# Layer 0's start by halves: loads, norm and split, two DMA queues, and a later place for the values' bias

## The diff under test

- x and ctx are loaded in halves, w0 as its first four blocks (queries and keys) and the rest. The order is x, constants, ctx, w0, second constants, second half of x, of ctx, rest of w0, then the tables.
- The norm of the first half runs to its end before the second half is centred. The second half's squares go to another buffer (h1T).
- ACT casts the first query half right behind the first key half. The first query parts are stored from ACT's DMA queue, all others from SP's.
- The first maxima are turned one pair earlier (n = -3 for -2). PE then heats, waits for the values' bias, clears the output banks and does the first subtraction there, before the scores of pairs 4 and 5; it heats only in the first three pairs.
- The values' bias moves on DVE from ahead of the first maxima to behind those of pair 3.

```diff
         loads = {
-            "x": [(xT[:, :], a["xT"])],
+            "x": [(xT[:, 0:HALF], a["xT"][:, 0:HALF])],
+            "x1": [(xT[:, HALF:], a["xT"][:, HALF:])],
...
-            "ctx": [(ctxT[:, :], a["ctxT"])],
+            "ctx": [(ctxT[:, 0:HALF], a["ctxT"][:, 0:HALF])],
+            "ctx1": [(ctxT[:, HALF:], a["ctxT"][:, HALF:])],
...
-            "w0": [(w0[:, :, :], a["w0"])],
+            "w0": [(w0[:, 0:4, :], a["w0"][:, 0:4, :])],
+            "w0r": [(w0[:, 4:, :], a["w0"][:, 4:, :])],
...
-        FIRST_TURNS = {-2: 0, **{4 * G - 1: G for G in range(1, GROUPS)}}
+        FIRST_TURNS = {-3: 0, **{4 * G - 1: G for G in range(1, GROUPS)}}
 
         def a0_pe(pe):
-            clear_outputs(pe)
             for n in range(-AHEAD, PAIRS + 5):
-                if n == 0:
-
-                    pe.wait_ge(made, 3)
-                    a0_less_max(pe, n)
                 if n + AHEAD < PAIRS:
                     a0_score(pe, n + AHEAD)
-                if n < 0:
-                    heat(5, 2)
+                if n < -3:
+                    heat(7, 2)
                 if 0 < n < PAIRS:
                     a0_less_max(pe, n)
                 if 2 <= n < PAIRS + 2:
                     a0_weigh(pe, n - 2)
                 if n in FIRST_TURNS:
                     a0_turn_maxima(pe, FIRST_TURNS[n])
+                if n == -3:
+
+                    heat(7, 3)
+                    pe.wait_ge(v0d, 2)
+                    pe.wait_ge(made, 3)
+                    clear_outputs(pe)
+                    a0_less_max(pe, 0)
...
         def a0_dve(v):
...
                     maxima(n + AHEAD)
                 if n in FIRST_TURNS:
                     G = FIRST_TURNS[n]
+                    if G == 0:
+
+                        bias_values()
                     v.wait_ge(a0["turned"], G + 1)
...
         def l0_attn_pe(pe):
+            first, second = l0_norms()
             pe.wait_ge(lit, 1)
-            glow(11)
-            n = Norm(0, xT)
-            norm_center(pe, n, x_ready(0))
+            glow(9)
+            norm_center(pe, first, x_ready(0))
             glow(2)
-            norm_vary(pe, n)
+            norm_vary(pe, first)
             glow(2)
-            norm_widen(pe, n)
-            keys(0)(pe)
+            norm_widen(pe, first)
+            pe.wait_ge(ld["ctx"], 16)
+            pe.wait_ge(ld["w0"], 16)
+            l0_project(pe, 0, 1)
             norm_ready(0)(pe, 0)
             l0_project(pe, 0, 0)
-            keys(1)(pe)
+
+            norm_center(pe, second, lambda eng, i: x_ready(0)(eng, 1))
+            pe.wait_ge(ld["ctx1"], 16)
+            l0_project(pe, 1, 1)
+            norm_vary(pe, second)
+            norm_widen(pe, second)
             norm_ready(0)(pe, 1)
             l0_project(pe, 1, 0)
...
         def l0_attn_dve(v):
...
-            norm_dve(v, 0, xT, hT, None)
+            first, second = l0_norms()
+            norm_copy(v, first)
+            norm_invert(v, first)
+            norm_scale(v, first, hT, None)
             v.wait_ge(ld["c2"], 16)
             rope_products(v, 0, 1)
             tt = nc.vector.tensor_tensor
             rope_products(v, 0, 0)
             rope_sum(v, tt, 0, 0)
+            norm_copy(v, second)
+            part_rest(v, tt, 0, 0)
+            norm_invert(v, second)
             rope_products(v, 1, 1, (0,))
-            part_rest(v, tt, 0, 0)
+            part_last(v, tt, 0, 0)
+            norm_scale(v, second, hT, None)
             rope_products(v, 1, 1, (1,))
-            part_last(v, tt, 0, 0)
             rope_products(v, 1, 0)
...
         def l0_attn_act(act):
             act.wait_ge(made, 1)
-            norm_act(act, 0, xT, x_ready(0), following=ACT.Exp)
-            part_act(act)
+            first, second = l0_norms()
+            warm(act, ACT.Sqrt)
+            norm_square(act, first, None)
+            norm_root(act, first)
+            part_cast(act, 0, 1, 0)
+            part_cast(act, 0, 0, 0)
+            norm_square(act, second, None)
+            part_cast(act, 0, 1, 1)
+            norm_root(act, second)
+            part_cast(act, 0, 0, 1)
+            keep(act, 0, 0)
+            warm(act, ACT.Exp)
+            for x, k in ((1, 0), (0, 0), (1, 1), (0, 1)):
+                part_cast(act, 1, x, k)
...
-            load("x", "c", "ctx", "w0", "c2", "t")
+            load("x", "c", "ctx", "w0", "c2", "x1", "ctx1", "w0r", "t")
```

More of the change, by code:

```diff
@@ L223, in build @@
         d_sb = probT[:, 1, :, :]
-        ld = {k: sem("ld_" + k) for k in ("x", "c", "ctx", "w0", "c2", "t", "m0", "w1", "e1", "w2", "f2", "w3", "m3", "r3", "out")}
+        ld = {k: sem("ld_" + k) for k in ("x", "c", "ctx", "w0", "c2", "x1", "ctx1", "w0r", "t", "m0", "w1", "e1", "w2", "f2", "w3", "m3", "r3", "out")}
         ld["e1a"] = ld["e1b"] = ld["e1"]
@@ L298, in build, with __init__ @@
         class Norm:
-            def __init__(self, k, src, has_mean=True, bank=0):
+            def __init__(self, k, src, has_mean=True, bank=0, only=None):
                 self.src, self.has_mean = src, has_mean
@@ L304, in __init__ @@
                 self.sq, self.xc, self.std, self.rstd, self.bank = sq, xc, std, rstd, bank
+                self.turns = list(enumerate(self.chunks)) if only is None else [(only, self.chunks[only])]
             def wait(self, eng, step, i):
@@ L309, in norm_center @@
         def norm_center(pe, n, wait_src):
-            for i, (lo, hi) in enumerate(n.chunks):
+            for i, (lo, hi) in n.turns:
                 if n.has_mean:
@@ L333, in norm_vary @@
         def norm_vary(pe, n):
-            for i, chunk in enumerate(n.chunks):
+            for i, chunk in n.turns:
                 n.wait(pe, "squared", i)
@@ L433, in wait @@
                 if k == 0:
-                    eng.wait_ge(ld["x"], 16)
+                    eng.wait_ge(ld[("x", "x1")[i]], 16)
                     eng.wait_ge(ld["c"], 16)
@@ L634, in build, with part_cast @@
         CUT, REST, DONE, KEPT = (("cut", "kcut"), ("rest", "krest"), ("done", "kdone"), ("kept", "kkept"))
[L636 to L643, removed]
+        def part_cast(act, i, x, k):
+            if k == 0:
+                act.wait_ge(l0_summed[x], i + 1)
+                nc.scalar.copy(parts[:, i, x, 0, :], (q_all, k_all)[x][:, half(i)]).then_inc(part[CUT[x]], 1)
+            else:
+                act.wait_ge(part[REST[x]], i + 1)
+                nc.scalar.copy(parts[:, i, x, 1, :], sq[:, half(x)]).then_inc(part[CUT[x]], 1)
         def rope_products(v, i, x, ws=(0, 1)):
@@ L696, in l0_attn_pool, with keep @@
             nc.gpsimd.tensor_copy(causalb[:, :], causal[:, :]).then_inc(made, 1)
-        def part_sp(sp):
[L700 to L706, removed]
+        def keep(eng, b, x):
+            i, cols_ = b // 2, slice(S * (b % 2), S * (b % 2) + S)
+            eng.wait_ge(part[DONE[x]], i + 1)
+            for s0, s1, k in SLOT_PARTS:
+                src = (parts[:, i, x, 0:s1 - s0, cols_] if x == 0 else
+                       parts[:, i, x, k:k + 1, cols_].broadcast_to([P, s1 - s0, S]))
+                eng.dma_start(qkscratch[b, x, s0:s1].rearrange("s f n -> f s n"), src).then_inc(part[KEPT[x]], 16)
+        def part_sp(sp):
             def land(b, x):
@@ L715, in part_sp @@
                 for x in (1, 0):
-                    keep(b, x)
+                    if (b, x) != (0, 0):
+                        keep(sp, b, x)
                 if b >= 2:
@@ L866, in a0_dve, with bias_values @@
         def a0_dve(v):
+            def bias_values():
+                v.wait_ge(ld["t"], 16 * len(loads["t"]))
+                v.wait_ge(v0, 1)
+                for i in range(2):
+                    bias = bv[:, 0:1, :].broadcast_to([P, 4, D])
+                    nc.vector.tensor_tensor(v9[:, 4 * i:4 * i + 4, :, 0:HD], ps[:, 4 + i, :].rearrange("p (t h d) -> p t h d", t=4, h=H),
+                                            bias.rearrange("p t (h d) -> p t h d", h=H), ALU.add).then_inc(v0d, 1)
             def maxima(p):
@@ L945, in l0_project, with l0_norms @@
                                  start=True, stop=True).then_inc(l0_projected[x], 1)
+        def l0_norms():
+            first, second = (Norm(0, xT, only=i) for i in range(2))
+            second.sq = h1T
+            return first, second
         def l0_attn_pe(pe):
[L948 to L954, removed]
+            first, second = l0_norms()
             pe.wait_ge(lit, 1)
-            glow(11)
-            n = Norm(0, xT)
-            norm_center(pe, n, x_ready(0))
+            glow(9)
+            norm_center(pe, first, x_ready(0))
             glow(2)
-            norm_vary(pe, n)
+            norm_vary(pe, first)
             glow(2)
-            norm_widen(pe, n)
-            keys(0)(pe)
+            norm_widen(pe, first)
+            pe.wait_ge(ld["ctx"], 16)
+            pe.wait_ge(ld["w0"], 16)
+            l0_project(pe, 0, 1)
             norm_ready(0)(pe, 0)
             l0_project(pe, 0, 0)
-            keys(1)(pe)
```

(5 more changed lines are left out.)

## The program it belongs to

```python
x = x + jnp.tanh(g_xattn[0]) * _L0_xattn_ref(_layernorm(x, axis=-1), ctx_1024, ctx_1024, ...)

def _layernorm(x, axis=-1, eps=1e-05):
    m = jnp.mean(x, axis=axis, keepdims=True)
    v = jnp.var(x, axis=axis, keepdims=True)
    return (x - m) / jnp.sqrt(v + eps)

def _L0_xattn_ref(query, key, value, Wq, bq, Wk, bk, Wv, bv, Wo, bo):
    ...
    q = proj(query, Wq, bq)
    k = proj(key, Wk, bk)
    v = proj(value, Wv, bv)
    cos, sin = rope_tables(S, Hd)
    q = q * cos + rotate_half(q) * sin
    k = k * cos + rotate_half(k) * sin
    attn = jnp.einsum('bhqd,bhkd->bhqk', q, k) * scale
    attn_w = jax.nn.softmax(attn, axis=-1)
    out = jnp.einsum('bhqk,bhkd->bhqd', attn_w, v)
    out = jnp.einsum('bsd,ed->bse', out, Wo) + bo
    return out
```

## Where the time went without the edit

| what | value |
|---|---|
| time, median of 3 runs | 695.22 us (694.88 to 699.07) |
| the profiled execution: its time | 690.75 us |
| its span, slowest core | 689.0 us (cores 680.3 to 689.0) |
| PE / DVE / ACT / GpSimd busy | 89% / 58% / 46% / 12% |
| layer 0's first landing from scratch, first scores | 31.3 us |
| DMA rate in 2.2 to 7.9 us, per slice | 284, 347, 294, 228, 314 GB/s |
| first matmul of the norm, PE | 5.66 us |

### Profiler output for the unedited kernel

The page is one execution under the profiler, slowest core; times in us unless marked ns, Lnnn a source line. Parts: engine busy times, 40 slices in busy tenths (PEclk is TensorE's granted clock), DMA queues, the critical chain, the costliest instruction groups (busy, mean ns, idle before and its releaser), DMA issues.

```text
span 689.0 us, 16689 instructions; the slowest of 8 cores (680.3 to 689.0 us)
## 1 busy us (share of the span) xinstructions
PE 614.1 (89%) x7033; PEld 417.7 (61%) x7033; DVE 398.8 (58%) x771; ACT 320.0 (46%) x966; POOL 80.2 (12%) x116
## 2 busy tenths in 40 slices
PE   9489999999999799999979998899978869998777
PEld 4146666444545567767657776768965537776536
DVE  4598734555533667676488889554154664433744
ACT  3246664222323867764587776431313623432441
POOL 3311110000001000010001001010006003320100
PEclk9799999999999999999999999989986999998999
DMA  7788606000201100000200000060031040005000
GB/s 202 187 192 245 210 3 244 2 0 0 104 0 35 30 2 1 2 2 2 62 1 2 2 2 2 3 244 2 1 117 33 0 126 19 4 4 184 1 1 5
DMA packets 34938, 39.24 MB, mean 57 GB/s; under 512 B 14256, under 2 KB 32560, under 8 KB 33968
## 3 DMA queue, kind: packets, MB, share of 16 engines
q1 hardware_dynamic: 34864, 38.17, 18.6%
HBM read 31.28 MB, written 4.78 MB: 52 GB/s over the span
## 4 chain that ended last, share of the span: by engine, by line
PE 73%; DVE 14%; ACT 5%; issue 4%; DMA 2%; POOL 1%; SPq 0%; DVEq 0%; ACTq 0%; POOLq 0%
PE ps L1368 7%; PE ps L1397 5%; PE ps L1352 4%; PE ps L1408 4%; PE ps L1168 4%; PE ps L1180 4%; PE ps L1169 4%; PE ps L380 2%; PE ps L806 2%; PE ps L313 2%; PE ps L2073 2%; PE ps L337 2%; PE ps L1717 2%; PE ps L1379 2%; PE ps L1696 2%
## 5 line engine op out<-in xcount | busy, mean ns | idle before, releaser
L1471 DVE TENSOR_REDUCE negmax<-ps 128x4 f32<-128x1024 f32 (+1 forms) x64 | 69.5, 1087 | 46.2 <-PE ps L1368 45.8
L1445 ACT ACTIVATE prob<-ps,negmax 128x256 f32<-128x256 f32 (+1 forms) x176 | 76.9, 460 | 24.0 <-DVE negmax L1471 23.9
L1197 ACT ACTIVATE prob<-ps 128x512 f32<-128x512 f32 (+1 forms) x36 | 19.8, 549 | 68.0 <-PE ps L1132 44.6
L1207 DVE TENSOR_TENSOR prob<-prob,ps 128x512 f32<-128x512 f32 (+1 forms) x36 | 22.6, 628 | 46.3 <-ACT prob L1197 46.1
L873 DVE TENSOR_REDUCE km<-ps 128x2 f32<-128x512 f32 x64 | 40.9, 686 | 9.7 <-PE ps L766 8.9
L380 PE MATMUL ps<-identb 128*128 128x512 bf16 x132 | 43.2, 446 | 0.0
L1517 POOL COPY probT<-rsum 128x1024 f32<-128x1024 f32 x16 | 16.7, 1041 | 201.5 <-DVE rsum L1503 201.5
L1445 ACT ACTIVATE km<-ps,negmax 128x256 f32<-128x256 f32 (+1 forms) x80 | 35.0, 463 | 10.2 <-DVE negmax L1471 10.1
L1445 ACT ACTIVATION_READ_ACCUMULATOR prob<-ps,negmax 128x1 f32 x176 | 38.2, 217 | 0.0
L1180 PE MATMUL ps<-prob,mA 128*128 128x512 f32 (+1 forms) x88 | 34.5, 489 | 3.3 <-DVE prob L1212 2.4
L1168 PE MATMUL ps<-hT,mA 128*128 128x512 f32 (+1 forms) x88 | 36.0, 491 | 1.0 <-DVE km L1108 0.6
(11 more groups left out here) (376 smaller groups left out, 1269.4 us busy)
## 6 DMA issues: line engine op xcount, KB each, us to landing
arena<-in_e SPq DMA_DIRECT2D x2, 4096.0 KB, 13.4
arena<-qkscratch SPq DMA_DIRECT2D x16, 256.0 KB, 4.9
qkscratch<-arena SPq DMA_DIRECT2D x16, 192.0 KB, 4.7
mA<-in_m SPq DMA_DIRECT2D x1, 3072.0 KB, 12.0
w<-in_w SPq DMA_DIRECT2D x1, 2240.0 KB, 18.4
mA<-v_all SPq DMA_DIRECT2D x32, 64.0 KB, 2.1
w<-in_relv SPq DMA_DIRECT2D x1, 2048.0 KB, 9.6
mA<-in_m SPq DMA_DIRECT2D x1, 1920.0 KB, 12.2
```

The source lines that it names most:

```text
L1445: last = nc.scalar.activation(A.probs(u)[:, nk * i:nk * i + nk], ps[:, 2 * (u % 2) + p, :].rearrange("p (s k) -> p s k", s=2)[:, s, 0:nk], ...
L1471: nc.vector.tensor_reduce(negmax[:, u % 2, :], s, X, ALU.max, negate=True).then_inc(A.maxed.sem, 1)
```

## A guess before measuring

The prediction took layer 0's start, the first 48 us of 689, as bound by a chain of dependent steps, not a loaded engine. It summed 695.2 - 2.9 (earlier landing) + 2.4 (later maxima) = 694.7 us, range 691 to 697.5.

## Timing with the edit

Slower: a run takes 1.2% more time than it did.

| what | before | changed |
|---|---|---|
| median of 4 runs each, same chip | 696.35 us (694.88 to 699.07) | 704.77 us (704.12 to 707.95) |
| ratio | | 1.0118, 95% interval 1.0075 to 1.0162 |
| profiled execution: time / span of slowest core | 690.75 / 689.0 us | 704.70 / 702.9 us |
| median span of its eight cores | 686.6 us | 694.9 us |

The change made the kernel 1.2% slower; forecast was 694.7 us, 691 to 697.5.

The account below looks back on a forecast made before the run.

Parts of the forecast that it names:

- PE fills the time of the split: At the first turn: PE heats and does the first subtraction before the scores of pairs 4 and 5, issued earlier before.
- the maxima lose 2.4 us by the order: After the first turn: maxima of pairs 4 and 5 come later, four reduces at 0.62 us each, 2.4 us given back.
- GpSimd's split hides the bias: Behind the maxima of pair 3: the values' bias, 1.28 us on DVE, is covered by GpSimd splitting the first maxima.
- Landing at 28.4 us, 2.9 us gained: End of layer 0's scratch round trip, ahead of the first maxima: at about 28.4 us for 31.3, 2.9 us gained.
- the first rotation: Layer 0's start, after load and norm of the first half: rotation begins at 9.7 us for 12.23.
- stay as long: Scratch round trip of the split parts in layer 0's start: its DMA, 3.30 and 5.33 us, is unchanged.
- early cast: Query split: ScalarE casts the first query half first, formerly at 17.78 us; the second half's copy and square take that back.
- the second queue: Scratch round trip: another DMA queue issues its query half at once; no separate size given.
- the first 48 us: Layer 0's start, of 689 us: the stretch the change acts on, a chain of dependent steps and not a loaded engine.
- The strongest way to slower: Split's stores and second-half loads share DMA engines with the tables: landing gains only 1 us, maxima lose 2.4 us, 696.6 us.

## Looking back

### Why the prediction was wrong

The kernel became 1.2% slower, and the cause is the rearranged first turn. It left PE empty for 2.53 to 2.56 us while GpSimd split the first maxima (0.66 to 0.83 us before), and the matmuls behind it ran at a low granted clock, 0.50 to 0.74 of full on the eight cores for 8 us, where it had been 1.0. Added alone to the kernel before, the rearranged turn made undisturbed cores (mean granted clock 0.94 or more) 7.4 to 7.5 us longer on two chips (692.5 for 685.1 us, 692.3 for 684.8); the halved start alone made them 2.9 and 1.0 us shorter. On the first of these chips the two parts add up to 4.5 us, and the changed kernel was 4.9 us longer; where the 1.2% were measured the parts were not run alone. Point by point:

- **The failed step: that PE fills the time of the split, with no term in the sum for the clock.** The prediction had PE fill the time of GpSimd's split with heating and the first subtraction, and priced the rearranged first turn by the order of instructions alone, 2.4 us. But heating and subtraction come behind the turn, which waits for the split. The edit takes away what PE did during the split (the scores of pairs 4 and 5 and their heating), and PE stood empty for 2.56 us. Behind it the granted clock was half in the records, and in all there were 16.0 us of half clock between 30 and 100 us, for 7.1 before. The stretch from first score to ninth exponential became 20.9 us for 16.0. Adding only ten unread matmuls to the changed kernel brought it to 18.6 us, half-clock time to 5.5 us and the clock behind the turn to 1.0 on all cores. Its undisturbed cores were 0.7 us over the kernel before; the changed kernel without those matmuls was 4.9 us over it, on another chip. Moving the subtraction back without heating left the stretch at 21.4 us. The Trainium skill, "TensorE: Matmul & The Clock Gate", Part 1, says that "the default state is throttled, and activity releases the throttle"; the traces agree: with the subtraction moved back, four score matmuls took 0.39 us before an empty 2.54 us and four of the same shape 0.61 us after it.
- **That the maxima lose 2.4 us by the order: near in size, and in part by luck.** With the clock kept up by the extra unread matmuls the stretch was 18.6 us for 16.0. The 2.6 us left add up from the bias' 1.28 us and 1.36 us in which DVE waited for scores; neither was removed alone. The prediction had said that GpSimd's split hides the bias, but DVE had used that time for maxima, so its 1.28 us show in full. The 2.4 us were four reduces of 0.62 us, though by its own words half of the maxima of pairs 4 and 5 were done by then: its terms were other ones than those measured.
- **Landing at 28.4 us, 2.9 us gained: mis-sized.** The first pair of profiles has a gain of 0.8 us (first score 31.1 for 31.9, medians of eight cores). On the two chips of later runs a kernel with the old start, but the rearranged turn, had it at 32.8 and 32.9 us, and those with the halved start at 30.3 to 30.6, 2.2 to 2.5 us earlier. Up to the first rotation it was nearly right: 2.1 us were gained (11.1 for 13.2) where 2.5 were forecast. The round trip that was to "stay as long" didn't: on the cores shown, 3.37 and 6.30 us for 3.30 and 5.33, 1.0 us more, and from the queries' last part ready to the first score the median was 11.6 us for 10.1. The reason of it was not tested. The query split gained nothing from its early cast: from the end of the rotated sum to the last part it took 4.8 us both ways (14.34 to 19.16, before 16.20 to 21.02), since the second half's square and copy came between, as the prediction had said. Nor did the second queue on these cores, as the first queue too had issued 0.02 us behind that part before.
- **What lies behind the first 48 us: left out.** Another 3.8 us came there in the first pair of profiles (0.9, -0.4, 1.9 and 1.4 us by stretch). In the one of 1.9 us every core of the changed kernel had a clock of 0.8125 for 6 or 15 us (from about 208 us), and no core of the kernel before had; 15.1 us at that clock are worth at most 2.8 us (15.1 x 0.1875). In later runs, where the four undisturbed cores that were traced had none of it, the change cost 4.9 us. The smaller gain at the landing in the first pair, 0.8 for 2.2 us, would be a second part of the difference between its 8.3 us and these 4.9.
- **The strongest way to slower, landing gaining only 1 us, for 696.6 us: right in direction, short in size.** Even where landing gained only 0.8 us the time was 704.77 us, because this way too had nothing for the clock. That the loads share the DMA engines with the split's stores was not tested.

The changed kernel's window of that stretch (core 0); the last but two number is the clock:

```profile
190.00:208.00 18.00, 16.98 (x75) 10.45 (x73) 7.55 (x16) 5.34 (x12) 0.00 (x0) 0.91 0.20 63
208.00:224.00 16.00, 15.65 (x31) 6.36 (x29) 4.10 (x6) 3.73 (x6) 0.00 (x0) 0.83 0.00 0
```

The same page of the Trainium skill, in its note on the peak-current limiter, names a 13/16 clock (1.95 GHz) as a third state, for a die with three cores in dense matmuls; the level 0.8125 and PE's 15.65 busy of 16 us agree with it. The page has the whole die at it; with the rearranged turn alone two cores of a die had it for 158 us and the other two not at all, and this measurement decides here. That the change brought it on is not shown.

### What to carry to other kernels

Matmuls that nobody reads, and scores computed ahead, do two jobs: when an edit moves real work out of a wait, ask what then keeps PE busy in it, and price the clock as a term of its own. Moving a small operation (1.28 us of bias) from a time when its engine waits for a transfer to a time when that engine sets the pace can cost its whole length, even if another engine's work seems to hide it: ask what its own engine did in that time. Where runs scatter by more than the effect, stage times and the spans of undisturbed cores still separate the parts.

### What the runs showed of the hardware

- With an empty wait of 2.53 to 2.56 us on PE ahead of the first turn the mean granted clock in the 8 us behind it was 0.50 to 0.75 on every core of five profiles (on 10 of these 40 it had been half for 5 us and more ahead of the turn already); with a wait of 0.57 to 1.15 us there it was 1.0 on every core of four. Three heating matmuls took 1.46 us at the low clock and 0.82 us at the kept one. On core 0 of the first profile the low clock came back at 45 to 48 us, where PE had again waited for DVE.
- The clock of 0.8125 mostly came in long stretches of one length: 157 to 161 us in all on the four cores of the changed kernel that had them, 158 and 161 us with the halved start alone, 158 us with the turn alone. In that last case it came from about 207 us on, on one pair of cores and not on the rest. On one chip it began at 13 to 14 us on all cores instead, in both kernels with a halved start traced there.
- In the loop of layer 0 PE stood still for 2.28 us at 63.8 us and 2.09 us at 72.4 us on core 0 of the changed kernel, with no engine or transfer of data named as the releaser. Before, on core 3, the two longest such stops were 0.55 and 0.92 us. Summed per core (stops over 0.5 us, 50 to 100 us) the medians are 1.9 us before, 2.5 and 2.8 changed, 2.3 and 3.5 with the turn alone, and 0.3, 0.0 and 1.0 with the halved start alone. So part of the time behind the ramp may lie in them; what ends them was not tried.

```profile
66.08 0.63 PE L812 MATMUL ps<-prob,q_st 128*9 128x128 f32 x16 [2.28 <-issue]
...
74.48 0.60 PE L828 MATMUL ps<-consts,onorm 128*128 128x128 f32 x4 [2.09 <-issue]
```
